# A twelve-layer transformer kernel: the 64-wide-head attentions as one flow over eight batches

## The chip, the cores and the metric

The kernel runs on one core of a Trainium2 chip, in one launch. The time is device time in microseconds from the start of the program to its end, the median of three runs. A core has five engines with an instruction queue each: TensorE (PE; its weight loads are listed as PEld), VectorE (DVE), ScalarE (ACT), GpSimd (POOL) and SyncE (SP), which issues most DMAs. Each engine takes its queue in order; semaphores are the only thing that orders work between engines. Everything here is float32 apart from the masks.

## The reference, cut to what matters

The input `x` is (8, 256, 256): eight batches of 256 tokens of width 256. Twelve layers are added to it one after another, `x = x + layer(layernorm(x))`. Four of them are attentions with heads 64 wide, and only these are touched:

```
# layers 4 and 7: 16 heads, keys and values from ctx (8, 256, 192)
q = split(h @ Wq); k = split(ctx @ Wk); v = split(ctx @ Wv)     # 16 heads x 64
out = softmax(q k^T / 8) v;   x = x + merge(out) @ Wo + bo
# layer 9: 16 heads, keys and values from h, causal mask, no bias; adds h too
x = x + h + merge(softmax(mask(q k^T / 8)) v) @ Wo
# layer 10: 8 heads, keys and values from ctx
```

The other layers are attentions with heads 16 or 32 wide (0, 1, 3, 5, 6), a channel mixer (2) and two mixtures of experts (8, 11). They run one after another, each closed by a barrier of all engines.

## The kernel before, in words

`program` (L1583 and below) calls, for each layer, `weights` (which starts the load of the next layer's weights, L281) and then `attention` or another function. X, the running sum, stays in SBUF.

`attention` is a loop over four pairs of batches. Each turn of the loop is one block of five instruction streams and ends in `clear` (L207), a barrier of all engines that also sets the semaphores to zero. A turn goes in stages.

- Projections, in the order of `Prep.steps`. TensorE computes q (L795), k (L798) and v (L805), for both batches of the pair at once, in groups of 512 columns, into a ring of eight PSUM banks. DVE (L948, L975) and ACT (L726, L712) copy them to SBUF. In layers 4, 7 and 9 that is 96 matmul instructions (a float32 product is two), in layer 10 it is 48. The context `cT` comes by one DMA per pair (L648).
- Steps, `s` = 0 to 15 (layer 10: 0 to 7) and three more to drain. A step is one pair of heads of one batch. At step `s` TensorE computes the scores of step `s` (L832, preceded in layer 9 by two matmuls that lay down the mask, L825) into two banks out of four, so that two steps' scores can stand side by side; it transposes the probabilities of step `s-1` (L849, eight instructions, six under the causal mask); it multiplies the transposed probabilities of step `s-2` with the values (L889); and it transposes a block of broadcast reciprocal sums (L897) made by POOL (L685).
- DVE in a step: two maxima (L1016), one of the two copies of the transposed probabilities (L1023), the reciprocal of the sums (L1029), and the multiplication of the raw output by the transposed reciprocals (L1053). ACT in a step: four exponentials with their sums (L743), the other transposed copy (L752), the copy of the raw output (L760). So the probabilities are not normalized; the output is.
- The output product (L858) of each batch, 32 matmuls in layers 4, 7 and 9, stands once in the middle of the steps and once at the end. DVE adds it to X together with the residual that POOL prepared (L661, L1043).
- The layer normalization for the next pair (`norm_ahead`, L338: statistics L317, root L293 to L311, application L334) is put into five of the last steps on DVE, ahead of the maxima of that step. The root part is one piece of some 2.8 us. The transposes of the normalized `h` (L568) and their copies (L578, L587) come near the end of the turn.

The order on each engine is the order in which the code emits. There is no planner.

Of the kernel before, what the change touches and what calls it, by code (L numbers as in the profile page):

```python
# [18 lines left out]
NPAIR = B // 2  # L19
TT = 2 * S // P  # L20
KD = D // P
BANK = 512
EPS = 1e-5
# [81 lines left out]
class Core:  # L105


    def __init__(self, nc, ctx, dram):
        self.nc, self.dram = nc, dram

        def sb(name, shape, dt=F32):
            return ctx.enter_context(nc.sbuf_tensor(name, shape, dt))
# [31 lines left out]
        self.ident = sb("ident", [P, P])  # L144
        self.identb = sb("identb", [P, P], BF16)
        self.mask = {m: sb(f"mask_{m}", [P, 2, S], BF16) for m in ("causal", "window")}
        self.before = sb("before", [P, 2, S])
        self.iota = sb("iota", [P, P])
        self.first8 = sb("first8", [P, NE, NE])
# [8 lines left out]
        def sem(name):  # L158
            return ctx.enter_context(nc.semaphore(name))


        self.ctx_in = sem("ctx_in")
        self.stats = sem("stats")
        self.root_step = sem("root_step")
        self.gate_exp = sem("gate_exp")
# [5 lines left out]
        self.scores_ready = sem("scores_ready")  # L171
        self.negmax_ready = sem("negmax_ready")
        self.probs_ready = sem("probs_ready")
        self.pT_ready = sem("pT_ready")
        self.pT_copied_v = sem("pT_copied_v")
        self.pT_copied_a = sem("pT_copied_a")
# [11 lines left out]
        self.scattered = sem("scattered")  # L188
        self.stored = sem("stored")
        self.loop_sems = (self.ctx_in, self.stored)  # L190
        self.loop_count = 28
        self.x_in = sem("x_in")
        self.x_rest = sem("x_rest")
        self.consts = sem("consts")
# [19 lines left out]
def constants(k):  # L214

    nc = k.nc
    with nc.Block() as block:
# [7 lines left out]
        @block.vector  # L225
        def _(dve):
            dve.wait_ge(k.x_in, 16)
            for part in range(5):
                norm_ahead(k, dve, lambda t: k.X[:, 0, t, :], part)

        @block.gpsimd
        def _(pool):
# [31 lines left out]
            for n in range(2):  # L264
# [3 lines left out]
            nc.gpsimd.affine_select(out=k.mask["window"][:], in_=k.mask["causal"][:], compare_op=ALU.is_ge,  # L268
                                    fill=MASKED, base=P - 1, pattern=[[-P, 2], [1, S]],
                                    channel_multiplier=-1).then_inc(k.consts, 1)  # L270
    k.clear()


# [16 lines left out]
MAGIC = float(0x5F3759DF)  # L290
# [42 lines left out]
def norm_apply(k, dve, src, dst, t):  # L333
    k.nc.vector.tensor_scalar(dst[:, t, :], src, k.mv[:, t, 0:1], k.rstd[:, t:t + 1],  # L334
                              ALU.subtract, ALU.mult).then_inc(k.h_ready, 1)


def norm_ahead(k, dve, src, part, done=0, roots=0):  # L338


    if part < 2:
        for t in (2 * part, 2 * part + 1):
            norm_stats(k, dve, src(t), t)
    elif part == 2:
        norm_root(k, dve, done, roots)
    elif part < 5:
        for t in (2 * part - 6, 2 * part - 5):
            norm_apply(k, dve, src(t), k.h, t)


class Prep:
# [17 lines left out]
    def bank(self, n):  # L369
        return (n - len(self.steps)) % 8  # L370

    def copied(self, n, engine):

        return sum(1 for s in self.steps[0:n] if s[2] == engine)
# [680 lines left out]
        k.clear()  # L1055


def mixer(k, layer, out):

    nc = k.nc  # L1060
    wr, wk, wv = (k.w(layer, n, MIX).rearrange("p (c n) -> p c n", c=KD) for n in ("wr", "wk", "wv"))
# [5 lines left out]
    r = k.O[:, :, D:2 * D]  # L1067
# [505 lines left out]
    k.clear()  # L1573


OTHER = {2: mixer, 8: composed, 11: capacity}
ORDER = list(range(LAYERS))


def program(nc, dram, out):  # L1580
    with ExitStack() as ctx:
        k = Core(nc, ctx, dram)
        constants(k)  # L1583
        for n in ORDER:
            weights(k, n)
            if n in ATTN:
                attention(k, n)
            else:
                OTHER[n](k, n, out)

# [99 lines left out]
```

## Time and profile before

| | us |
|---|---|
| median of 3 runs (lowest, highest) | 3870.96 (3868.8, 3872.2) |
| the profiled execution, its own time | 3869.87 |
| its span | 3868.1 |
| PE busy | 3321.1 (86%) |
| PEld (weight loads) busy | 1979.3 (51%) |
| DVE busy | 1724.6 (45%) |
| ACT busy | 1382.7 (36%) |
| POOL busy | 333.3 (9%) |

Matmuls are pipelined and their ends are modelled, so the durations of neighbours overlap and the busy time of PE is not its work: how far apart two starts are tells more. In a timeline a row is one instruction, or several of one line merged: start, duration from the first's start to the last's end, engine, line, operation, output and inputs, shape, count, and in brackets the idle time of the engine just before with what ended it. The PEclk column is the granted TensorE clock as a share of full speed.

### The profile page before, as it was taken

The numbers are of one execution on the slowest core, as the hardware profiler recorded it, in microseconds if no ns is written. First come the engines' busy times: TensorE is split into PE (matmuls) and PEld (weight loads), VectorE is DVE, ScalarE is ACT, GpSimd is POOL, SyncE is SP. The second block draws the span as 40 slices with busy tenths as digits, with TensorE's granted clock in tenths as the row PEclk, the third lists the DMA queues.
The fourth block names the chain that finished last, engine by engine and source line by source line (L and its number), as shares of the span: only waits on it lengthen the run. The fifth ranks groups of instructions, "written<-read, shape, count | busy, mean of one in ns | idle before, by whom it ended". The sixth has DMA issues, their size and how long they took to land. (4 is left out here: it accounts for less than half of the span.)

```text
span 3868.1 us, 49901 instructions
## 1 busy us (share of the span) xinstructions
PE 3321.1 (86%) x16800; PEld 1979.3 (51%) x16860; DVE 1724.6 (45%) x4389; ACT 1382.7 (36%) x4676; POOL 333.3 (9%) x728
## 2 busy tenths in 40 slices
PE   7998868878999988789999999899999999972994
PEld 4555544444555555455555555564555555541663
DVE  5665573354433454446545433336433444442002
ACT  4554422223433443246544433300333443420110
POOL 1000001010000000000001000000000110113003
PEclk9999985688999996579999999999999999985997
DMA  1000000000000000010000000210000000022112
GB/s 47 0 0 17 8 21 40 0 0 16 1 4 4 4 14 1 0 45 0 0 26 5 0 4 4 116 80 3 21 0 0 0 6 5 4 107 116 55 55 76
DMA packets 18571, 87.50 MB, mean 23 GB/s; under 512 B 2286, under 2 KB 10701, under 8 KB 15040
## 3 DMA queue, kind: packets, MB, share of 16 engines
q1 hardware_dynamic: 15424, 79.03, 5.4%
q0 software_dynamic: 3072, 7.50, 0.7%
q8 instruction: 42, 0.69, 0.1%
q14 instruction: 33, 0.27, 0.0%
HBM read 72.74 MB, written 14.68 MB: 23 GB/s over the span
## 5 line engine op out<-in xcount | busy, mean ns | idle before, releaser
L743 ACT ACTIVATE Pb<-ps,nm 128x256 f32<-128x256 f32 (+1 forms) x1664 | 724.7, 448 | 765.2 <-DVE nm L1016 665.5
L1016 DVE TENSOR_REDUCE nm<-ps 128x2 f32<-128x512 f32 (+1 forms) x896 | 523.0, 627 | 143.5 <-PE ps L832 140.4
L849 PE MATMUL ps<-ident,Pb 128*128 128x128 f32 x2944 | 475.2, 290 | 110.9 <-ACT PT L752 52.2
L849 PEld LDWEIGHTS ps<-ident,Pb 128*128 128x128 f32 x2944 | 318.8, 144 | 296.4 <-ACT Pb L743 168.6
L832 PE MATMUL ps<-work 64*128 64x256 f32 (+3 forms) x3328 | 447.5, 390 | 0.0
L889 PE MATMUL ps<-PT,work 128*64 128x256 f32 (+3 forms) x3328 | 427.3, 377 | 2.0
L795 PE MATMUL ps<-hT,arena 128*128 128x512 f32 (+1 forms) x576 | 289.4, 664 | 69.8 <-PEq L207 67.6
L832 PEld LDWEIGHTS ps<-work 64*128 64x128 f32 (+1 forms) x3328 | 271.6, 193 | 147.1 <-issue 87.3
L685 POOL COPY rexp<-rs 128x128 f32<-128x128 f32 x560 | 150.5, 297 | 2276.9 <-DVE rs L1029 2276.9
L743 ACT ACTIVATION_READ_ACCUMULATOR Pb<-ps,nm 128x1 f32 x1664 | 338.9, 204 | 0.0
L1053 DVE TENSOR_TENSOR work<-ob,ps 128x256 f32<-128x256 f32 (+1 forms) x288 | 119.1, 414 | 399.7 <-ACT ob L760 379.8
L1023 DVE COPY PT<-ps 128x512 f32<-128x512 f32 (+2 forms) x448 | 263.5, 588 | 13.4 <-PE ps L849 12.6
L889 PEld LDWEIGHTS ps<-PT,work 128*64 128x64 f32 (+1 forms) x3328 | 192.2, 126 | 151.0 <-issue 85.7
L858 PE MATMUL ps<-arena,work 128*128 128x256 f32 x1120 | 261.7, 388 | 2.4 <-DVE work L1053 1.8
L752 ACT ACTIVATE PT<-ps 128x512 f32<-128x512 f32 (+2 forms) x448 | 237.2, 529 | 21.3 <-PE ps L849 21.3
L795 PEld LDWEIGHTS ps<-hT,arena 128*128 128x128 f32 x576 | 121.8, 216 | 224.3 <-issue 223.3
L858 PEld LDWEIGHTS ps<-arena,work 128*128 128x128 f32 x1120 | 211.9, 194 | 34.0 <-DVE work L1053 7.4
L975 DVE COPY work<-ps 128x512 f32<-128x512 f32 x112 | 77.5, 692 | 333.6 <-PE ps L805 333.6
L726 ACT ACTIVATE work<-ps,hm 128x512 f32<-128x512 f32 (+1 forms) x72 | 46.9, 663 | 333.5 <-PE ps L795 308.9
L798 PE MATMUL ps<-cT,arena 96*128 96x512 f32 x352 | 153.8, 592 | 0.0
L805 PE MATMUL ps<-arena,cT 96*128 96x512 f32 (+1 forms) x384 | 153.8, 557 | 0.0
L760 ACT ACTIVATE ob<-ps 128x256 f32<-128x256 f32 (+1 forms) x288 | 113.0, 392 | 79.9 <-PE ps L889 79.9
(245 smaller groups left out, 3467.4 us busy)
## 6 DMA issues: line engine op xcount, KB each, us to landing
work<-moe SPq DMA_DIRECT2D x10, 2048.0 KB, 27.3
arena<-moe SPq DMA_DIRECT2D x6, 2048.0 KB, 13.7
arena<-w SPq DMA_DIRECT2D x2, 4224.0 KB, 13.2
cT<-ctxT SPq DMA_DIRECT2D x16, 384.0 KB, 3.4
arena<-w SPq DMA_DIRECT2D x1, 4096.0 KB, 13.6
xb<-work SPq DMA_DIRECT2D x2, 2048.0 KB, 9.1
Pb<-xb SPq DMA_DIRECT2D x8, 512.0 KB, 4.8
arena<-w SPq DMA_DIRECT2D x2, 1282.0 KB, 5.7
```

Source lines behind the costliest of these rows:

```text
L685: nc.gpsimd.tensor_copy(to, rs).then_inc(k.rexp_ready, 1)
L743: nc.scalar.activation(k.Pb[:, s % 2, m, 0:keys], k.ps[:, 2 * (s % 2) + j, q * S:q * S + keys], ACT.Exp, bias=k.nm[:, s, m:m + 1], accum_o ...
L752: nc.scalar.activation(seen(k.PT[:, u % 2, 1, :]), seen(k.ps[:, 5, :]), ACT.Copy).then_inc(k.pT_copied_a, 1)
L795: i = nc.tensor.matmul(out[:, 0:NT], wq[:, m, c * P:(c + 1) * P], k.hT[:, m, 0:NT], start=m == 0, stop=m == KD - 1)
L798: i = nc.tensor.matmul(out[:, 0:NT], wk[:, m, c * P:(c + 1) * P], kv_in[0:kr, m, 0:NT], start=m == 0, stop=m == KD - 1)
L805: i = nc.tensor.matmul(out[:, 0:w], kv_in[0:kr, m, t * P:(t + 1) * P], wv[:, m, c0:c0 + w], start=m == 0, stop=m == KD - 1)
L832: i = nc.tensor.matmul(k.ps[:, 2 * (s % 2) + j, q * S:q * S + keys], k.QT[rows, qc, a * L.TB + q * P:a * L.TB + (q + 1) * P], KT[rows, c, ...
L849: i = nc.tensor.transpose(k.ps[:, 4 + j, o:o + P], k.Pb[:, u % 2, 2 * j + qt, kt * P:(kt + 1) * P], k.ident[:])
L858: i = nc.tensor.matmul(k.ps[:, 7, q * D:(q + 1) * D], OT[:, c, o:o + P], wo[:, c, :], start=c == 0, stop=c == L.NC - 1)
L889: i = nc.tensor.matmul(out, v, k.PT[:, u % 2, j, kt * L.TB:(kt + 1) * L.TB - q0], start=start, stop=stop, skip_group_check=True)
L1016: nc.vector.tensor_reduce(k.nm[:, s, 2 * j:2 * j + L.nt], src, AX.X, ALU.max, negate=True).then_inc(k.negmax_ready, 1)
L1023: nc.vector.tensor_copy(seen(k.PT[:, u % 2, 0, :]), seen(k.ps[:, 4, :])).then_inc(k.pT_copied_v, 1)
```

## The change

Layers 4, 7, 9 and 10 get a function of their own, `flow`. The other layers keep `attention`. `flow` has no loop and no barrier inside the layer. All eight batches run as one series of `GT` steps (64, in layer 10 32), and all is written out.

- A step `g` has, on TensorE: the scores of step `g` into banks 0 and 1 (one pair of banks, which the exponentials of `g-1` must have left); the items of the step's first slot; the transposes of `g-1`; the items of the second slot; the values product of `g-1`. ACT and DVE go through the same slots in the same order.
- An item is a piece of work for another batch: q or k of two chunks of 128 for the 256 tokens of one batch, 512 columns of v for 128 tokens, the four transposes of `h` of one batch, or the output product of 128 tokens. `Flow` places them: during batch `u` the q, k and v of batch `u+1` and the transposes for `u+2`, spread evenly over the slots, and in batches 1 to 4 the two output items of batch `u-1` (from the fifth slot on). Batch 7 has those of batches 4 to 6, and its own come after the last step. The items of batch 0 come before the first step. Items rotate through banks 2, 3 and 7, and are copied by ACT, ACT, DVE in turn; output items are added to X by DVE.
- The probabilities are now scaled: DVE multiplies all four 256-wide blocks of a step by the reciprocal sums, between the transposed copy and the second slot, and the transposes wait for it. The reciprocal's broadcast by POOL, its transposes and the product L1053 are gone. ACT copies the values product straight to `OT`.
- The normalization is cut into seven pieces, spread over the steps of even batches, after the scaling.
- The two matmuls for the mask in layer 9 read a new constant of 384 columns instead of 512. The maxima there are taken over the unmasked columns alone.
- The context comes by one DMA per batch. The bias is added by POOL into X itself.

```diff
@@ constants
+            nc.gpsimd.tensor_copy(k.triangle[:, 0:S], k.mask["causal"][:, 1, :])
+            nc.gpsimd.tensor_copy(k.triangle[:, S:S + P], k.mask["causal"][:, 0, 0:P])
@@ class Flow, placing of the items
+            slots = 2 * self.NSU
+            placed = [(x * slots // len(prep), 0, n, it) for n, (x, it) in enumerate(zip(range(len(prep)), prep))]
+            if late:
+                first = 4
+                placed += [(first + x * (slots - first) // len(late), 1, n, it)
+                           for n, (x, it) in enumerate(zip(range(len(late)), late))]
...
+    def pieces(self, i):
+        return min(7, -(-7 * i // (self.NSU - 1)))
+
+    def bank(self, n):
+        return (2, 3, 7)[n % 3]
@@ def flow, the stream of TensorE
+                    if g:
+                        pe.wait_ge(k.probs_ready, 4 * g)
+                    if masked:
+                        for j in range(2):
+                            nc.tensor.matmul(k.ps[:, j, 0:used], k.identb[:], k.triangle[:],
+                                             start=True, stop=False, skip_group_check=True)
...
+                for n in F_.slot(g, 0):
+                    tensor_item(pe, n)
+                if g:
+                    s = g - 1
...
+                    pe.wait_ge(k.probs_scaled, s + 1)
+                    for j in range(2):
+                        if s:
+                            pe.wait_ge(k.pT_copied_a if j else k.pT_copied_v, s)
+                        for n, (kt, qt) in enumerate(tiles):
+                            m = nc.tensor.transpose(...)
...
+                for n in F_.slot(g, 1):
+                    tensor_item(pe, n)
+                if g:
...
+                    pe.wait_ge(k.pT_copied_v, s + 1)
+                    pe.wait_ge(k.pT_copied_a, s + 1)
+                    (values product: kt outer, j inner)
@@ the stream of ScalarE
+                        act.wait_ge(k.negmax_ready, 2 * g + j + 1)
+                            nc.scalar.activation(probs(g, j, qt), k.ps[:, j, lo:hi], ACT.Exp, ...)
+                for n in F_.slot(g, 0):
+                    scalar_item(act, n)
+                    act.wait_ge(k.pT_ready, 2 * g)
+                    nc.scalar.activation(k.PT[:, (g - 1) % 2, 1, 0:used], k.ps[:, 5, 0:used], ...)
+                for n in F_.slot(g, 1):
+                    scalar_item(act, n)
+                    act.wait_ge(k.av_ready, g)
+                    nc.scalar.activation(OT[u % 4][:, i, :], k.ps[:, 6, 0:S], ACT.Copy)
@@ the stream of VectorE
+                        dve.wait_ge(k.scores_ready, 2 * g + j + 1)
+                            m = nc.vector.tensor_reduce(k.nm[:, g % 16, 2 * j:2 * j + 2], ...)
+                for n in F_.slot(g, 0):
+                    vector_item(dve, n)
+                    nc.vector.tensor_copy(k.PT[:, (g - 1) % 2, 0, 0:used], k.ps[:, 4, 0:used])
+                    dve.wait_ge(k.probs_ready, 4 * (g + 1))
+                    nc.vector.reciprocal(r, k.sums[:, g % 16, :])
+                        m = nc.vector.tensor_tensor(x, x, r.unsqueeze(2).to_broadcast([P, 4, S]), ALU.mult)
+                    m.then_inc(k.probs_scaled, 1)
+                    for piece in range(F_.pieces(i), F_.pieces(i + 1)):
+                        norm_part(dve, u, piece)
+                for n in F_.slot(g, 1):
+                    vector_item(dve, n)
@@ program
-            if n in ATTN:
+            if n in FLOW:
+                flow(k, n)
+            elif n in ATTN:
                 attention(k, n)
```

## Rows read from the trace of the kernel before

**Rows 1.** Windows of layers 4, 7, 9, 10: length, then busy (count) by engine, clock.

```profile
944.40:1441.66 497.26, 465.22 (x2344) 271.49 (x2344) 211.21 (x478) 206.66 (x693) 43.23 (x132) 0.98 0.02 6
1992.52:2486.75 494.23, 462.01 (x2336) 269.42 (x2336) 210.58 (x477) 206.05 (x692) 43.23 (x132) 0.99 0.02 8
2705.66:3185.35 479.69, 450.95 (x2312) 256.93 (x2344) 203.04 (x478) 186.17 (x693) 43.23 (x132) 0.98 0.01 5
3185.35:3451.60 266.25, 238.02 (x1184) 138.39 (x1184) 119.50 (x293) 104.99 (x348) 26.29 (x68) 0.97 0.02 7
```

**Rows 2.** Windows: starts of layers 4, 9, 10, and layer 5 without its start.

```profile
944.40:966.00 21.60, 19.19 (x42) 9.10 (x43) 3.70 (x6) 2.95 (x5) 2.34 (x1) 0.76 0.22 73
2705.66:2727.30 21.64, 19.21 (x42) 9.09 (x43) 3.70 (x6) 2.97 (x5) 2.34 (x1) 0.76 0.28 104
3185.35:3205.20 19.85, 17.45 (x34) 7.65 (x35) 1.56 (x3) 3.59 (x6) 2.35 (x1) 0.83 0.10 28
1466.00:1700.00 234.00, 188.45 (x858) 111.06 (x857) 108.76 (x472) 72.75 (x349) 4.98 (x16) 0.56 0.02 9
```

**Rows 3.** Timeline of one step of layer 4: start, duration, engine, line.

```profile
1141.34 1.28 DVE L1016 TENSOR_REDUCE nm<-ps 128x2 f32<-128x512 f32 x2
1141.40 1.09 PE L889 MATMUL ps<-PT,work 128*64 128x256 f32 x8
1142.12 0.47 ACT L743 ACTIVATE Pb<-ps,nm 128x256 f32<-128x256 f32 x1 [1.15 <-DVE nm L1016]
1142.42 0.44 PE L897 MATMUL ps<-ident,rexp 128*128 128x128 f32 x2
...
1142.79 1.13 PE L832 MATMUL ps<-work 64*128 64x256 f32 x8
...
1143.85 0.66 PE L849 MATMUL ps<-ident,Pb 128*128 128x128 f32 x4
1143.93 0.61 ACT L752 ACTIVATE PT<-ps 128x512 f32<-128x512 f32 x1
1144.41 0.41 ACT L760 ACTIVATE ob<-ps 128x256 f32<-128x256 f32 x1
...
1144.68 0.63 PE L849 MATMUL ps<-ident,Pb 128*128 128x128 f32 x4 [0.18 <-ACT PT L752]
1144.85 0.42 DVE L1053 TENSOR_TENSOR work<-ob,ps 128x256 f32<-128x256 f32 x1 [1.54 <-ACT ob L760]
...
1145.24 0.44 PE L889 MATMUL ps<-PT,work 128*64 128x256 f32 x2
```

**Rows 4.** Timeline over the end of a pair and the start of the next, layer 4.

```profile
1186.77 1.04 PE L568 MATMUL ps<-ident,h 128*128 128x128 f32 x8
...
1187.64 7.07 PE L858 MATMUL ps<-arena,work 128*128 128x256 f32 x32
...
1196.82 15.70 PE L795 MATMUL ps<-hT,arena 128*128 128x512 f32 x32 [2.10 <-PEq L207]
...
1196.87 2.34 POOL L661 TENSOR_TENSOR res<-X,arena 128x1024 f32<-128x1024 f32 x1 [11.68 <-POOLq L207]
...
1212.35 13.90 PE L798 MATMUL ps<-cT,arena 96*128 96x512 f32 x32
```

**Rows 5.** Timeline of one step of layer 9, TensorE alone.

```profile
2760.80 0.88 PE L889 MATMUL ps<-PT,work 128*64 128x256 f32 x8
...
2761.61 0.44 PE L897 MATMUL ps<-ident,rexp 128*128 128x128 f32 x2
...
2762.41 0.93 PE L832 MATMUL ps<-work 64*128 64x128 f32 x8
...
2763.26 0.88 PE L849 MATMUL ps<-ident,Pb 128*128 128x128 f32 x6
```

**Rows 6.** Groups of DVE by form, whole span: count, busy and mean ns, idle.

```profile
L1193 DVE TENSOR_TENSOR Pb<-res 128x1024 f32<-128x1024 f32 x1 | 1.2, 1226 | 0.0
L317 DVE BATCH_NORM_STATS2 st<-X 128x6 f32 x192 | 69.4, 411 | 0.0
```

More of the change, by code:

```diff
@@ L146, in __init__ @@
         self.mask = {m: sb(f"mask_{m}", [P, 2, S], BF16) for m in ("causal", "window")}
+        self.triangle = sb("triangle", [P, 3 * P], BF16)
         self.before = sb("before", [P, 2, S])
@@ L162, in __init__ @@
         self.ctx_in = sem("ctx_in")
+        self.ctx_odd = sem("ctx_odd")
         self.stats = sem("stats")
@@ L173, in __init__ @@
         self.probs_ready = sem("probs_ready")
+        self.probs_scaled = sem("probs_scaled")
         self.pT_ready = sem("pT_ready")
@@ L190, in __init__ @@
         self.loop_sems = (self.ctx_in, self.stored)
-        self.loop_count = 28
+        self.loop_count = 30
         self.x_in = sem("x_in")
@@ L1055, in attention, with __init__, slot, copied @@
         k.clear()
+class Flow:
+    def __init__(self, L):
+        self.NSU = L.H // 2
+        self.GT = B * self.NSU
+        self.items = []
+        self.at = {}
+        self.prologue = 0
+        turn = 0
+        for u in range(-1, B):
+            prep = []
+            if u < 0:
+                prep += [("hT", 0, 0), ("hT", 1, 0)]
+            if u + 1 < B:
+                prep += [("q", u + 1, c) for c in range(0, L.nch, 2)]
+                prep += [("k", u + 1, c) for c in range(0, L.nch, 2)]
+                prep += [("v", u + 1, (t, c)) for t in range(2) for c in range(0, L.NV, BANK)]
+            if 0 <= u and u + 2 < B:
+                prep += [("hT", u + 2, 0)]
+            late = []
+            if 1 <= u <= B - 4:
+                late = [("o", u - 1, q) for q in range(2)]
+            if u == B - 1:
+                late = [("o", v, q) for v in range(B - 4, B - 1) for q in range(2)]
+            slots = 2 * self.NSU
[4 more added lines that the diff above has]
+                           for n, (x, it) in enumerate(zip(range(len(late)), late))]
+            if prep and prep[-1][0] == "hT":
+                placed[len(prep) - 1] = (slots - 1, 0, len(prep), prep[-1])
+            placed.sort(key=lambda e: e[0:3])
+            for slot, _, _, (kind, v, c) in placed:
+                engine = "v"
+                if kind != "o":
+                    engine = "aav"[turn % 3]
+                    turn += 1
+                where = -1 if u < 0 else u * slots + slot
+                self.at.setdefault(where, []).append(len(self.items))
+                self.items.append((kind, v, c, engine))
+        self.last = []
+        for q in range(2):
+            self.last.append(len(self.items))
+            self.items.append(("o", B - 1, q, "v"))
+    def slot(self, g, half):
+        return self.at.get(2 * g + half, []) if g < self.GT else []
+    def pieces(self, i):
+        return min(7, -(-7 * i // (self.NSU - 1)))
+    def bank(self, n):
+        return (2, 3, 7)[n % 3]
+    def copied(self, n, engine):
+        return sum(1 for s in self.items[0:n] if s[3] == engine)
+    def ends(self, kinds, u):
+        return max(n for n, s in enumerate(self.items) if s[0] in kinds and s[1] == u) + 1
@@ L1573, in capacity @@
     k.clear()
+FLOW = (4, 7, 9, 10)
 OTHER = {2: mixer, 8: composed, 11: capacity}
```

283 lines of the change are left out of this document (added).

## The prediction

> **What bounds the kernel now.** I read the windows of the four layers first. Layers 4, 7, 9 and 10, the ones the change rewrites, take 497.3, 494.2, 479.7 and 266.3 us, 1737.4 of the span of 3868.1 us [rows 1]. Nothing else of the kernel changes except two small copies at the start. In these windows TensorE's matmul column is busy 1616 of 1737 us, 93%, and DVE, ACT and POOL are all under 45%. Taken at its word, that says TensorE is the bound and only 121 us can be had.
>
> The timeline of one step of layer 4 says otherwise [rows 3]. A step (one pair of heads of one batch) repeats every 3.84 us, the distance between the two L889 starts. From start to start TensorE's parts take: values times probabilities (L889) 1.02 us until L897; the two transposes of the reciprocals 0.37 until L832; the scores 1.06 until the first L849; the eight transposes 0.66 and 0.63, broken by a wait for ACT. Eight transposes in a row cost less: L568 to L858 is 0.87 [rows 4]. So 3.3 us of each 3.84 are work as TensorE can do it, and of that 0.37 goes with the change. What sets 3.84 is a loop through two in-order queues: DVE's maxima start at 1141.34, ACT's exponentials at 1142.12, ACT's copy L752 at 1143.93, L760 at 1144.41, DVE's L1053, which had waited 1.54 us, at 1144.85, and the next maxima right behind it. TensorE waits inside that loop.
>
> The Trainium skill (Perfetto Trace Analysis, Identifying the Most-Contended Engine) says that matmul busy time is no measure of headroom and that the weight-load share is. This trace agrees: weight loads are 271.5 of 497.3 us, 55%, in layer 4 [rows 1]. By the matmul column the gain could not pass 121 us plus the removed transposes; by the weight-load share no such ceiling stands. My sum below uses neither.
>
> The rest of a pair of batches (123 us, four to a layer) has TensorE alone: 96 projection matmuls of 512 columns, the output products, the barrier (2.10 us idle before L795), and a slow start: 15.70 us for 32 matmuls where the same number next to it takes 13.90, so 1.8 us are lost to the clock [rows 4]. Projections and softmax are never in flight together. That is the slack the change goes for.
>
> **The change, part by part.**
>
> *Matmuls.* The projections keep their columns, but q and k are cut per batch: eight matmuls of 256 columns for four of 512. From (7.07-0.38)/31 a 256-wide one takes 0.216 us in a row, from (13.90-0.59)/31 a 512-wide one 0.43 [rows 4], so an item is 1.73 or 1.72 us. An output item of layers 4, 7 and 9 has 16 of them, 3.46 us; of layer 10, 8, 1.73 us. The skill (Perfetto Trace Analysis, Optimizing Tensor Performance) says larger matmuls are more efficient, which speaks against the cut; the rows put it at 0.01 us an item, under 3 us in all. The 0.37 us of reciprocal transposes go from each of the 224 steps (64 in three layers, 32 in layer 10).
>
> *A step with an item on each side.* Scores 1.06, item 1.73, transposes 0.87, item 1.73, values 1.02, and about 0.15 for entering and leaving full-height matmuls (the scores to L849 gap is 0.09 over their streaming): **6.56 us**. L568 to L858 shows that full-size groups follow each other without a gap.
>
> *Does the softmax hide in it?* From the scores' start at 0: maxima at 1.2, exponentials 0.78 later at 2.0, their end and ACT's next slot 1.81 later at 3.8, an item copy there 0.55 (L752 to L760 is 0.48 for the same size), then ACT's transpose copy 0.61 (L752), visible at 5.0. TensorE needs it at 5.5. Slack 0.5 us [rows 3]. DVE: maxima to 2.4, item or transpose copy to 4.5, then the new multiplication of the probabilities, 1024 columns, 1.23 us by L1193 [rows 6], done at 6.0; TensorE needs it only in the next step. A piece of the normalization (two statistics 0.7, or root steps up to 1.3) and an item copy 0.65 end by 7.7, when the next maxima are due. So DVE has hardly any room in the steps with root pieces and about 0.5 in others. L1053, L760's place in the loop and POOL's copies go; the normalization no longer stands in one piece ahead of the maxima.
>
> *Steps short of items* are set by the loop scores, maxima, exponentials, ACT copy, values, which the change leaves in: 1.06+0.1+0.78+1.81+0.67+1.02 = **5.45 us**, longer than the old 3.84, because scores have one buffer now, not two. With an ACT copy in the first slot it is 6.0, with only the first slot filled the transposes' copy (0.9 us) is open to view: 5.64. I take 5.7 for one item. An output item alone: 1.06+0.06+3.46+0.87+0.9+1.02 = 7.37.
>
> *Layer 4, 64 steps,* by the placement rule: 34 with two items, 223.0; 8 with one, 45.6; 6 with only a transposition of h, 33.0; 4 with projection and output in one slot, 9.1 each, 36.4; 4 with output and projection on two sides, 8.3 each, 33.2; in the last batch 2 empty, 10.9, and 6 with one output item, 44.2. Sum 426.3. Ahead of them: block and barrier 2.6, h transposed and copied 2, twelve items 20.7. Behind them: transposes, copy, values, evacuation 3.4, two output items 6.9, addition and barrier 1.8: 12.1.
>
> *The cold start* stays once per layer. The granted clock was 0.76 over the first 21.6 us of layers 4 and 9 and 0.83 over the first 19.9 of layer 10 [rows 2]: 5.2, 5.2 and 3.4 us lost; for layer 7 I take the 1.8 of a pair. Three such starts and barriers a layer go.
>
> So layer 4: 426.3+25.3+5.2+12.1 = 468.9; layer 7: 465.5.
>
> *Layer 9.* Scores with the mask: the mask is now 384 columns twice, from the 0.53 before L832 some 0.42, plus 0.86 to L849; six transposes 0.65 (6 by 0.109, the pace of L568), values 0.81 (L889 to L897) [rows 5]. A full step is 1.28+3.46+0.65+0.15+0.81 = 6.35; loop steps 5.0 to 5.3 by the same reckoning, output steps 7.0, 8.0 and 8.7. In layer 4's order of kinds: 215.9+42.4+30+34.8+32+10+42 = 407.1, plus 25.3, 5.2 and 12: 449.6.
>
> *Layer 10,* 32 steps: 16 full 105.0; 2 with one item 11.4; 2 short 11.0; 6 with three items 8.3 each 49.8; 4 with output and h 5.7 each 22.8; 2 empty 10.9; 210.9. Ahead 2.6+2+10.4+3.4, behind 8.6: 237.9.
>
> *Costed at nothing:* the context loads (two batches ahead, no wait for more than one shows now), the two POOL copies at the start (behind DVE's first normalization), POOL's bias additions (one per pair beside 50 us of steps), the longer program. Their bounds are 0 and, if each of the 16 POOL additions of 2.34 us [rows 4] held DVE for its full length, 37 us, most of it in slack.
>
> *Sum:* 468.9+465.5+449.6+237.9 = 1621.9 against 1737.4: 115.5 less. I add 0.1 us a step for waits that land late (the rows show 0.17 or 0.18 us idle at two of TensorE's five changes), 22.4 us. Change -93.1 against the profiled execution's 3869.9, which is 1.1 below the median shown: 3776.8, and **3778 us** on the median's footing. From both sides: without the allowance 3756 (3777.9-22.4), and with short waits of the loop overlapping the items better than I reckon, another 25 less; with the 0.5 us slack not there, see the first rival.
>
> **Rivals.**
>
> *The ACT and DVE queues hold TensorE in full steps too.* For: the slack is 0.5 us, and the copies stand in program order behind four exponentials. Against: DVE and ACT were 42% busy in layer 4 [rows 1], and the parts above add up to 4.6 to 5.2 us of a full step for DVE. Price: 0.4 us in the 118 full steps, 47 us: 3825.
>
> *The loop's short steps matter little* because work carries over from full ones: 106 steps that I priced 0.5 us or more above their matmuls' time. At 0.5 us each, 3778-53 = 3725.
>
> *The clock.* The slower case. Empty and one-item steps leave TensorE idle for up to 2.5 us where the step shown has one of 0.4 (four transposes fill 0.44 of the 0.83 between the two L849 rows). If the granted clock falls there as in layer 5, where it is 0.56 while the matmul column is 80% busy [rows 2], the full steps behind run at half rate. TensorE would be the bound, so each 1% of mean clock costs about 16 us; from 0.98 the gain of 92 us is gone at 0.92, and at 0.90 the time is 3910. For: each short pause at a pair's end now costs clock. Against: layer 4's steps hold 1.00 with more transposes and fewer matmuls than the new ones.
>
> *It doesn't overlap:* an item's matmuls and the softmax run after one another because an item waits for its bank. Three banks rotate and a copy is 0.7 of 1.73 us, so this needs a copy late by a whole item. It would give about the time of before, 3870.
>
> **How the numbers follow.** Forecast 0.50, first rival 0.20, short steps cheap 0.14, clock 0.09 (slower in nearly all of it), no overlap 0.07 (0.03 same, the rest on either side). Faster by over 0.2% (7.7 us, what a measurement here can tell) 0.87, same 0.03, slower 0.10. The range runs from the second rival to past the first: 3715 to 3850; beyond it lie the clock and the no-overlap cases above and a little below.
>
> **What would show it.** Layers 4 and 7 at 465 to 470 us, layer 9 near 450, layer 10 near 238. A full step of layer 4 at 6.6 to 6.7 us from scores to scores, with no wait before the values product; if that wait shows with ACT's copy as releaser, the first rival has it. Last-batch steps of 7.4 us and empty ones of 5.5. The multiplication at 1.2 us with nobody waiting for it. The granted clock at 0.98 or more in the four windows; below 0.95 my sum is wrong. If the steps are right and a layer is off, the head or tail of the flow is mis-sized.

## The result, and the profile after

The changed kernel takes 3748.27 us (median; 3744.82 to 3750.64) against 3871.17 us before, run beside it: a ratio of 0.9683, 95% interval 0.9666 to 0.9699. That is 123 us less; 93 less were forecast (3778 us, range 3715 to 3850). Its profiled execution took 3747.46 us with a span of 3745.6, 122.5 under the span before.

First the four layers, as windows between the issues of the weight loads, with the columns of [rows 1]:

```profile
940.50:1406.51 466.01, 431.02 (x2464) 303.27 (x2464) 257.97 (x467) 222.42 (x710) 9.41 (x4) 0.99 0.02 7
1952.34:2421.00 468.66, 432.93 (x2464) 304.21 (x2464) 257.98 (x467) 222.53 (x710) 9.42 (x4) 0.99 0.03 9
2638.47:3089.31 450.84, 420.08 (x2464) 298.34 (x2464) 227.05 (x659) 201.84 (x710) 9.41 (x4) 0.98 0.02 6
3089.31:3328.70 239.39, 222.31 (x1248) 155.56 (x1248) 142.56 (x291) 112.90 (x358) 9.41 (x4) 0.97 0.03 8
```

| | before | forecast | after |
|---|---|---|---|
| layer 4 | 497.3 | 468.9 | 466.0 |
| layer 7 | 494.2 | 465.5 | 468.7 |
| layer 9 | 479.7 | 449.6 | 450.8 |
| layer 10 | 266.3 | 237.9 | 239.4 |
| the four | 1737.4 | 1621.9, and 22.4 of allowance | 1624.9 |
| the rest of the span | 2130.7 | unchanged | 2120.7 |

In layer 4 the weight loads went from 55% to 65% of the window (303.27 of 466.01), while the matmul column went from 93.6% to 92.5%. Its idle time hardly moved: over the four layers the windows less the busy time leave 121 us before and 119 us after, and the busy time fell by 110 us, close to the whole gain of 112.5. So the gain did not come out of the idle time in that column. A large part of it can be named. The two transposes of reciprocals took 0.37 us of a step [rows 3], 83 us of TensorE's work in 224 steps, and they are gone. No run here puts them back, so how the 112.5 us divide between work taken away and time better filled is an estimate, 83 to 30, and not shown.

TensorE in layer 4 after the change, the answer to [rows 3]: a full step, a step with an item in the second slot only, and the beginning of the next.

```profile
989.34 1.14 PE L1393 MATMUL ps<-work 64*128 64x256 f32 x8
990.40 1.99 PE L1256 MATMUL ps<-cT,arena 96*128 96x256 f32 x8
992.24 1.04 PE L1408 MATMUL ps<-ident,Pb 128*128 128x128 f32 x8
993.11 1.88 PE L1261 MATMUL ps<-arena,cT 96*128 96x512 f32 x4
994.92 1.08 PE L1423 MATMUL ps<-PT,work 128*64 128x256 f32 x8
995.94 1.13 PE L1393 MATMUL ps<-work 64*128 64x256 f32 x8
997.00 1.09 PE L1408 MATMUL ps<-ident,Pb 128*128 128x128 f32 x8
997.93 1.88 PE L1261 MATMUL ps<-arena,cT 96*128 96x512 f32 x4
1000.39 1.08 PE L1423 MATMUL ps<-PT,work 128*64 128x256 f32 x8 [0.58 <-ACT PT L1364]
1001.40 1.14 PE L1393 MATMUL ps<-work 64*128 64x256 f32 x8
```

From scores (L1393) to scores the full step is 6.60 us and no row in it has idle time. The short step is 5.46 and ends in a wait of the values product (L1423) for ScalarE's copy. How the loop closes is seen in a step that holds only the transposes of `h`, all engines:

```profile
1008.11 0.38 ACT L1371 ACTIVATE work<-ps 128x256 f32<-128x256 f32 x1 [0.43 <-PE ps L1423]
...
1009.06 1.09 PE L1408 MATMUL ps<-ident,Pb 128*128 128x128 f32 x8
1009.16 1.29 DVE L1447 TENSOR_REDUCE nm<-ps 128x2 f32<-128x512 f32 x2 [1.54 <-PE ps L1393]
...
1009.88 0.48 ACT L1357 ACTIVATE Pb<-ps,nm 128x256 f32<-128x256 f32 x1 [1.39 <-DVE nm L1447]
...
1011.69 0.61 ACT L1364 ACTIVATE PT<-ps 128x512 f32<-128x512 f32 x1
1011.85 0.18 DVE L1459 RECIPROCAL rs<-sums 128x4 f32<-128x4 f32 x1 [0.80 <-ACT Pb L1357]
1012.06 1.23 DVE L1469 TENSOR_TENSOR Pb<-Pb,rs 128x1024 f32<-128x1024 f32 x1
1012.44 1.08 PE L1423 MATMUL ps<-PT,work 128*64 128x256 f32 x8 [1.86 <-ACT PT L1364]
```

The transposes are done at 1010.15; ScalarE's copy of them starts at 1011.69, behind the four exponentials. The values product waits 1.86 us for it, and the next scores stand behind that product.

The steps of layer 4 (64 steps, so 63 distances), from the first weight load of the scores to the next (us, a batch to a line):

```
4.72  6.61  5.95  6.61  6.60  5.47  6.59  5.47
6.61  6.60  9.18  6.61  6.60  8.32  6.59  5.47
6.61  6.61  9.18  6.61  6.60  8.32  6.59  5.47
6.61  6.61  9.18  6.61  6.60  8.32  6.59  5.47
6.61  6.61  9.18  6.61  6.60  8.32  6.59  5.47
6.61  6.61  5.73  6.61  6.60  5.47  6.59  5.47
6.61  6.04  6.61  5.95  6.61  5.96  6.59  5.95
5.47  5.68  8.82  7.45  7.45  7.45  7.45
```

Most of it repeats to 0.01 us. The 5.68 and the 8.82 in the last line do not belong to the pattern. They are the second of two empty steps, each with a wait of 2.3 us, and the step behind it. From 1348.00 to 1351.40 the granted clock is 0.50, the lower of its two levels (the half clock in what follows). Layer 7 has the same order of work and one more slow step, 8.25 us in place of 6.61. It stands behind a single step that waited 1.86 us:

```profile
2193.16 1.08 PE L1423 MATMUL ps<-PT,work 128*64 128x256 f32 x8 [1.86 <-ACT PT L1364]
2194.17 1.83 PE L1393 MATMUL ps<-work 64*128 64x256 f32 x8
```

```profile
2194.50:2197.90 3.40, 3.40 (x13) 2.30 (x10) 1.38 (x3) 1.30 (x6) 0.00 (x0) 0.50 0.00 0
```

Over the four layers such steps cost some 13 us, an estimate from their excess over the same steps elsewhere.

### The profile page after: what moved, and what is told of

Same layout as the page of the kernel before. It is cut to its first block and busy times, and to the rows that moved or that the text cites. A ratio compares the mean times of both kernels' runs of the same rounds, so it can differ in the third digit from the quotient of the medians.

```text
span 3745.6 us, 48639 instructions
## 1 busy us (share of the span) xinstructions
PE 3199.0 (85%) x17264; PEld 2098.8 (56%) x17292; DVE 1865.3 (50%) x4547; ACT 1438.5 (38%) x4738; POOL 215.5 (6%) x282
## 5 line engine op out<-in xcount | busy, mean ns | idle before, releaser
L1423 PE MATMUL ps<-PT,work 128*64 128x256 f32 (+1 forms) x1792 | 232.8, 380 | 102.6 <-ACT PT L1364 101.8
L1447 DVE TENSOR_REDUCE nm<-ps 128x2 f32<-128x512 f32 x320 | 206.2, 686 | 218.8 <-PE ps L1393 218.4
L1067 DVE TENSOR_REDUCE nm<-ps 128x2 f32<-128x512 f32 (+1 forms) x448 | 236.2, 571 | 118.2 <-PE ps L883 116.6
L1393 PE MATMUL ps<-work 64*128 64x256 f32 (+1 forms) x1792 | 246.1, 394 | 0.0
L1423 PEld LDWEIGHTS ps<-PT,work 128*64 128x64 f32 x1792 | 118.1, 137 | 221.8 <-issue 195.0
L1249 PE MATMUL ps<-hT,arena 128*128 128x256 f32 x896 | 222.3, 395 | 0.8 <-ACT hT L1291 0.8
L1393 PEld LDWEIGHTS ps<-work 64*128 64x128 f32 x1792 | 157.5, 190 | 95.4 <-issue 84.5
L883 PE MATMUL ps<-work 32*128 32x256 f32 (+1 forms) x1536 | 206.3, 389 | 0.0
L1469 DVE TENSOR_TENSOR Pb<-Pb,rs 128x1024 f32<-128x1024 f32 x160 | 196.0, 1225 | 5.5
L940 PE MATMUL ps<-PT,work 128*32 128x256 f32 (+1 forms) x1536 | 192.1, 370 | 0.0
L1357 ACT ACTIVATION_READ_ACCUMULATOR Pb<-ps,nm 128x1 f32 x896 | 181.6, 203 | 0.0
## 6 DMA issues: line engine op xcount, KB each, us to landing
arena<-w SPq DMA_DIRECT2D x1, 4096.0 KB, 12.4
```

What stands on the lines that cost most here:

```text
L883: i = nc.tensor.matmul(k.ps[:, 2 * (s % 2) + j, q * S:q * S + keys], k.QT[rows, qc, a * L.TB + q * P:a * L.TB + (q + 1) * P], KT[rows, c, ...
L1067: nc.vector.tensor_reduce(k.nm[:, s, 2 * j:2 * j + L.nt], src, AX.X, ALU.max, negate=True).then_inc(k.negmax_ready, 1)
L1249: i = nc.tensor.matmul(out[:, x * S:(x + 1) * S], wq[:, m, (c + x) * P:(c + x + 1) * P], k.hT[:, m, a * S:(a + 1) * S], start=m == 0, stop ...
L1357: nc.scalar.activation(probs(g, j, qt), k.ps[:, j, lo:hi], ACT.Exp, bias=k.nm[:, g % 16, m:m + 1], accum_out=k.sums[:, g % 16, m:m + 1]).t ...
L1393: m = nc.tensor.matmul(k.ps[:, j, lo:hi], QT[a][rows, i, qt * P:(qt + 1) * P], KT[a][rows, i, 0:hi - lo], start=not masked, stop=True, ski ...
L1423: m = nc.tensor.matmul(k.ps[j * L.dh:(j + 1) * L.dh, 6, q0:S], V[u % 2][:, kt, (2 * i + j) * L.dh:(2 * i + j + 1) * L.dh], k.PT[:, s % 2, ...
```

## The experiments

Every kernel was timed beside the kernel before, in turn on the same chip. Theory, before they ran: a step is the sum of TensorE's parts where both slots are full, and the loop scores, maxima, exponentials, transposed copy, values where they are not; the gain is the projections laid into the softmax's time. Rivals: TensorE's work alone sets the time whatever the order; or the barriers, loops and slow starts that went are the gain. A third was not tested: that most of the gain is the 83 us of reciprocal transposes that left TensorE. All the variants of the changed kernel leave these transposes out.

**1. Both items ahead of the transposes.**

```diff
+            placed = [(slot - slot % 2, b, n, it) for slot, b, n, it in placed]
```

> The changed kernel with the second slot of every step moved into the first, so both items stand before the transposes and nothing stands between the transposes and the values product. Theory (the placing on two sides hides the transposed copies): a two-item step goes from 6.61 us to about 7.45, as the last batch's steps with one long item in the first slot already take; 118 such steps plus 12 with three items and a few short ones: +110 us, 3855 to 3865. Rival 1 (TensorE's work alone sets the steps, order is free): unchanged, 3748 within 5. Rival 2 (the gain came from the barriers and loops that went): unchanged too.

3870.78 us, ratio to before 1.0014 (0.9996 to 1.0032). The whole gain is gone. A full step is 7.45 us, the number expected. The first full step with its copies, TensorE and the two copying engines:

```profile
1010.73 1.14 PE L1394 MATMUL ps<-work 64*128 64x256 f32 x8
1011.80 3.70 PE L1262 MATMUL ps<-arena,cT 96*128 96x512 f32 x8
...
1015.34 1.04 PE L1409 MATMUL ps<-ident,Pb 128*128 128x128 f32 x8
...
1015.98 0.69 DVE L1456 COPY PT<-ps 128x512 f32<-128x512 f32 x1 [2.79 <-PE ps L1409]
1016.41 0.60 ACT L1365 ACTIVATE PT<-ps 128x512 f32<-128x512 f32 x1 [0.28 <-PE ps L1409]
...
1017.15 1.08 PE L1424 MATMUL ps<-PT,work 128*64 128x256 f32 x8 [0.78 <-ACT PT L1365]
1018.17 1.13 PE L1394 MATMUL ps<-work 64*128 64x256 f32 x8
```

TensorE waits 0.78 us behind the transposes for the copies. Nothing stands there any more to cover them. The total is 122.5 us above the changed kernel where 107 to 117 were expected. Both rivals said "unchanged" and fall: every barrier is still gone and TensorE's work is the same. So neither the missing barriers nor the work taken from TensorE shows in the time unless the items are placed well. What either is worth by itself this run does not tell.

**2. All items of a batch in one slot.**

```diff
+            placed = [(slot if it[0] == "hT" or u < 0 else 2, b, n, it) for slot, b, n, it in placed]
```

> The changed kernel with all q, k, v and output items of a batch in one slot, the first of its second step; everything else, barriers gone included, as changed. Theory (overlap is the whole gain, and the single pair of score banks costs without it): seven of eight steps at 5.47 us (5.09 in layer 9), the lump at 1.73 us an item: layers 4 and 7 about 104 us longer each, layer 9 97, layer 10 46, in all 4090 to 4110, slower than the kernel before. Rival 2 (the gain came from the barriers, loops and slow starts that went): still faster than the kernel before, under 3850.

4266.43 us (2 runs), ratio 1.1046 (1.0976 to 1.1116). Slower than before, as expected, but 160 us more than reckoned. The short steps did not keep to 5.47 us; in layer 4 they took anything from there to 7.3. In them a mean granted clock of 0.83 shows, and the same eight score matmuls take 1.78 us where they took 1.13.

```profile
1000.00:1035.00 35.00, 23.92 (x143) 15.49 (x140) 21.55 (x44) 15.25 (x55) 2.35 (x1) 0.83 0.00 1
```

```profile
998.49 1.98 PE L1424 MATMUL ps<-PT,work 128*64 128x256 f32 x8 [2.30 <-ACT PT L1365]
1000.39 1.78 PE L1394 MATMUL ps<-work 64*128 64x256 f32 x8
1002.10 1.09 PE L1409 MATMUL ps<-ident,Pb 128*128 128x128 f32 x8
1005.50 1.98 PE L1424 MATMUL ps<-PT,work 128*64 128x256 f32 x8 [2.30 <-ACT PT L1365]
```

**3. The same with the gaps filled,** to tell the clock from queues and waits. In each step without an item four float32 matmuls more, written to a bank that no one reads then; their results are not used.

```diff
+                if not F_.slot(g, 0) + F_.slot(g, 1):
+                    copies(pe, sum(len(v) for w, v in F_.at.items() if w <= 2 * g + 1))
+                    for n in range(4):
+                        nc.tensor.matmul(k.ps[:, 7, 0:S], k.ident[:], k.before[:, 0, :], start=True, stop=True, ...)
```

> The kernel with all items in one slot (4266 us), and in each step without an item four more float32 matmuls of 256 columns on TensorE, whose result nothing reads, between the transposes and the values product: 1.73 us of work in a gap of 1.9 us. In the kernel without them the steps took 5.5 to 7.1 us at a granted clock of 0.83. Theory (the gaps cost the clock, and the clock the steps): with the gaps filled the steps go to 5.5 us and the whole is faster though TensorE does more, 4100 to 4150. Rival (the steps vary from queues and waits, not from the clock): as slow or slower, 4266 or more.

4095.4 us (2 runs), ratio 1.0587 (1.0566 to 1.0609): 171 us faster by doing more. Nearly every empty step is 5.46 or 5.47 us, at full clock:

```profile
994.00:1027.00 33.00, 29.39 (x197) 20.99 (x195) 23.88 (x53) 16.27 (x56) 2.02 (x1) 1.00 0.02 7
```

```profile
1001.54 1.08 PE L1429 MATMUL ps<-PT,work 128*64 128x256 f32 x8 [0.57 <-ACT PT L1365]
1002.55 1.13 PE L1394 MATMUL ps<-work 64*128 64x256 f32 x8
1003.62 1.09 PE L1409 MATMUL ps<-ident,Pb 128*128 128x128 f32 x8
1004.55 1.89 PE L1417 MATMUL ps<-before,ident 128*128 128x256 f32 x8
1007.01 1.08 PE L1429 MATMUL ps<-PT,work 128*64 128x256 f32 x8 [0.57 <-ACT PT L1365]
```

So my arithmetic for experiment 2 (4090 to 4110 us) was right but for the clock, and the clock is the mechanism of the prediction's slower rival, there where six steps in a row are empty. In the changed kernel short steps come singly or in twos, and the clock fell behind some of them only.

**4. More work for VectorE.**

```diff
+                    if not masked:
+                        x = k.Pb[:, g % 2, :, :]
+                        nc.vector.tensor_tensor(x, x, k.ones[:, 0:4].unsqueeze(2).to_broadcast([P, 4, S]), ALU.mult)
+                        (and a semaphore step)
```

> The changed kernel with one more multiplication of 1024 columns (by ones) on VectorE in each of the 160 unmasked steps, 1.2 us and a semaphore step each, 200 us of VectorE in all. Theory (VectorE has 0.5 to 1.5 us to spare in a full step and its scaling is needed only in the next one): +10 to +30 us, from the steps with root pieces. Rival (VectorE binds the changed kernel, the first rival of the prediction): +150 to +200 us.

3771.47 us, ratio 0.9774 (0.9727 to 0.982): 23 us more than the changed kernel for some 196 us of VectorE work (160 by 1.226). In layer 4 full steps stay at 6.61 but for a handful of 7.0 to 7.3 in the batches that carry the normalization and three of 8.25. These three are the clock: the trace's clock record has the half clock at the start of each, as at the one in layer 7 of the changed kernel. The first rival of the prediction, as far as it was VectorE's, falls.

**5. The normalization in one piece.**

```diff
-        return min(7, -(-7 * i // (self.NSU - 1)))
+        return 7 if i > self.NSU // 2 - 1 else 0
```

> The changed kernel with all seven pieces of the normalization in one step of each even batch (the fourth, in layer 10 the second), 5.8 us of VectorE in a row. Theory (VectorE has 0.5 to 1 us to spare in such a step, beyond that the next maxima are late and with them the step's exponentials): 3 to 4 us for each of 16, some of it absorbed where the next step has room: +40 to +60 us, 3790 to 3810. Rival (VectorE's lateness is absorbed by TensorE's items): within 10 us of 3748.

3804.5 us, ratio 0.9824 (0.9808 to 0.984): 56 us more, 3.5 for each of the 16. The maxima are late, ScalarE waits 5.17 us for them, and the values product behind it 3.07:

```profile
991.72 1.28 DVE L1447 TENSOR_REDUCE nm<-ps 128x2 f32<-128x512 f32 x2
992.43 0.47 ACT L1357 ACTIVATE Pb<-ps,nm 128x256 f32<-128x256 f32 x1 [5.17 <-DVE nm L1447]
...
995.48 1.08 PE L1423 MATMUL ps<-PT,work 128*64 128x256 f32 x8 [3.07 <-ACT PT L1364]
```

**6. One layer alone.**

```diff
-FLOW = (4, 7, 9, 10)
+FLOW = (10,)
```

> Only layer 10 runs as one flow, layers 4, 7 and 9 as before. Theory (the layers' gains add, and the 10 us that layers 3 and 5, untouched, came out shorter are the TensorE clock's, not the change's): layer 10 at 239 to 240 us, the whole 27 us under the kernel before, 3844, give or take what the clock does in layers 3 and 5 (365.9 and 252.1 us before, 360.8 and 247.0 after). Rival (the new constants and semaphores make layers 3 and 5 faster): layers 3 and 5 at 361 and 247 us, the whole near 3834.

3842.08 us, ratio 0.9946 (0.992 to 0.9972): 26 us less, where 27 were expected, with an interval from 11 to 31. Layer 10's gain comes without the other three; no run has those without it. Layers 3 and 5, which run the old `attention` in every kernel here:

```profile
577.35:938.16 360.81, 288.21 (x1384) 161.59 (x1384) 165.12 (x452) 104.29 (x209) 34.70 (x44) 0.74 0.03 12
1434.17:1689.03 254.86, 201.42 (x912) 121.59 (x912) 117.38 (x518) 76.62 (x364) 4.99 (x16) 0.57 0.02 5
```

Layer 3 is the short 361 here, layer 5 the long 255. Over the thirteen profiles layer 3 is 366 four times (the kernel before, experiments 1 and 7, and the kernel "both together" below) and 361 nine times. Layer 5 is anything from 243.5 to 258.2 us in twelve of them, with no relation to what was changed, and 235 in experiment 7, whose edit is in `attention` itself. The long layer 3, in the kernel before:

```profile
578.50:944.40 365.90, 292.48 (x1384) 162.94 (x1384) 165.12 (x452) 104.30 (x209) 34.67 (x44) 0.73 0.03 12
```

The same 1384 matmul instructions are busy for 4.3 us more, while VectorE's and ScalarE's sums agree within 0.1 us: the difference is in TensorE alone. Both layers run at a granted clock well under full. By the clock records layer 3 is at the half clock for 194.5 us in each of the four long profiles and for 184.2 us in the nine short ones. Those 10.3 us at half speed account for the 5.1 us. Why it is one or the other no experiment was aimed at. The same spread is in the whole time: of 19 executions of the kernel before, taken beside experiments 1, 2, 4 and 6, five took 3843.5 to 3847.3 us at a mean granted clock of 0.907, the others 3864.6 to 3873.8 at 0.899 to 0.902.

**7. What set a step before.** The kernel before with one exchange on ScalarE, the raw output's copy ahead of the transposed one.

```diff
+                    (if u = s-2 ends a chunk) nc.scalar.activation(k.ob[...], k.ps[:, 6, 0:L.TB], ACT.Copy)
                     nc.scalar.activation(seen(k.PT[:, u % 2, 1, :]), seen(k.ps[:, 5, :]), ACT.Copy)
-                    (if u = s-2 ends a chunk) nc.scalar.activation(k.ob[...], k.ps[:, 6, 0:L.TB], ACT.Copy)
```

> The kernel before with one exchange: ScalarE copies the raw output (L760) ahead of the transposed probabilities (L752). Theory (a step of 3.84 us is set by the loop maxima, exponentials, L752, L760, VectorE's product L1053, next maxima, and not by TensorE): L752 leaves the loop, 0.48 us off, steps of 3.4 to 3.5 us in layers 4, 7 and 10, a little less off in 9; about 0.4 us in some 190 steps, and a little in the narrow-head layers: 3780 to 3800. Rival (TensorE, 93% busy in those layers, is the bound): 3868, unchanged.

3819.46 us, ratio 0.9872 (0.9856 to 0.9889): 54 us under the kernel before beside it. The distances from scores to scores over a pair of batches in layer 4, the kernel before and then this one (us; 16 steps):

```
4.46 3.76 3.48 3.48 3.48 3.79 3.84 3.84 3.84 4.49 11.68 3.48 3.48 3.98
4.46 3.76 3.48 3.48 3.48 3.48 3.48 3.48 3.48 3.78 10.92 3.48 3.48 3.78
```

(The first two steps' scores follow each other at once and count as one start.) The 3.84 us steps are 3.48 now, as expected. But only four steps of sixteen had taken 3.79 or 3.84; five took 3.48 before as well. In those VectorE's products (L1053 at 1129.48 and 1133.32) already stood 3.84 us apart while TensorE's steps were 3.48 apart: with two steps' scores in its banks TensorE ran ahead of the loop for a while, and then had to wait for it. In a step of this run TensorE has no idle time:

```profile
1136.56 0.44 PE L897 MATMUL ps<-ident,rexp 128*128 128x128 f32 x2
1136.93 1.13 PE L832 MATMUL ps<-work 64*128 64x256 f32 x8
1137.22 0.39 ACT L753 ACTIVATE ob<-ps 128x256 f32<-128x256 f32 x1
1137.48 0.62 ACT L759 ACTIVATE PT<-ps 128x512 f32<-128x512 f32 x1
1137.64 0.42 DVE L1053 TENSOR_TENSOR work<-ob,ps 128x256 f32<-128x256 f32 x1 [1.06 <-ACT ob L753]
...
1137.99 1.09 PE L849 MATMUL ps<-ident,Pb 128*128 128x128 f32 x8
1138.09 1.29 DVE L1016 TENSOR_REDUCE nm<-ps 128x2 f32<-128x512 f32 x2
1138.88 0.47 ACT L743 ACTIVATE Pb<-ps,nm 128x256 f32<-128x256 f32 x1 [0.78 <-DVE nm L1016]
1139.02 1.09 PE L889 MATMUL ps<-PT,work 128*64 128x256 f32 x8
```

Nothing in TensorE's work changed, so the loop through ScalarE and VectorE did bound the steps of 3.84 us. The steps of 3.48 are TensorE's own, in both kernels. That is why the total fell by less than I wrote, 54 for 70 to 90. Layers 4, 7, 9 and 10 gave 12.4, 11.1, 13.6 and 1.5 us, 39 in all. In layer 4 a pair gains 0.31 and three times 0.36 in those four steps and 1.7 in three others (4.49, 11.68 and 3.98 before). Most of the remaining 15 us lie in layer 5, 17 us shorter in this profile. It runs the edited function too, and by the spread told above its share cannot be put down to the exchange.

**8 to 11. Towards a better placing.** The short steps' loop first: both transposed copies on VectorE.

```diff
-                    nc.scalar.activation(k.PT[:, (g - 1) % 2, 1, 0:used], k.ps[:, 5, 0:used], ACT.Copy)
+                    dve.wait_ge(k.pT_ready, 2 * g)
+                    nc.vector.tensor_copy(k.PT[:, (g - 1) % 2, 1, 0:used], k.ps[:, 5, 0:used])
```

> The changed kernel with both copies of the transposed probabilities on VectorE, one after the other, none on ScalarE. Theory (a step short of items is set by scores, maxima, exponentials, ScalarE's copy, values): the copy no longer stands behind the exponentials, so a short step with an item only in the second slot or none goes from 5.47 us to about 4.85, where the wait for the exponentials of the step takes over; steps with items only in the first slot grow by 0.5 us, since two copies follow one another behind the transposes; full steps stay at 6.6. In all -10 to +5 us, 3740 to 3753. Rival (the short step is set by something else, the scaling or the output copy): it stays at 5.47.

3737.13 us, ratio 0.9665 (0.9649 to 0.9681). Short steps are 4.81 or 4.82 us for 5.47, as expected; those with an output item alone in the first slot 7.71 for 7.45, half of the 0.5 expected. Both say that ScalarE's copy closed the loop. Full steps stay at 6.60 or 6.61 (two of 6.70 in layer 4) with 0.6 us less for ScalarE in each, so ScalarE does not bound them either. And the slow steps are gone: from the first scores of layer 4 to its end the granted clock is 1.00, though short steps, single and in twos, stand where they stood. The total is 3 us under the range that I wrote. In this profile the four layers gave 22 us and layer 5 took back 8, so the sum is a gain at the edge of what can be told from the changed kernel.

Then the outputs in empty second slots:

```diff
-                placed += [(first + x * (slots - first) // len(late), 1, n, it) ...]
-                placed[len(prep) - 1] = (slots - 1, 0, len(prep), prep[-1])
+                if self.NSU == 8:
+                    where = (5, 15) if len(late) == 2 else (5, 7, 9, 11, 13, 15)
+                else:
+                    where = (7, 7) if len(late) == 2 else (1, 3, 3, 5, 5, 7)
+                placed += [(x, 1, n, it) for n, (x, it) in enumerate(zip(where, late))]
+                placed[len(prep) - 1] = (slots - 2, 0, len(prep), prep[-1])
```

> The changed kernel with the output items put into second slots that were empty (layers 4, 7, 9: slots 5 and 15 of batches 1 to 4 and the odd slots from 5 on in the last batch, h's transposes one slot earlier; layer 10: slot 7, and 1, 3, 3, 5, 5, 7 in the last batch). Theory: nothing open behind the transposes and short steps filled; in layer 4 9.18 to 8.3, 8.32 to 5.5, 5.47 to 7.0 us in each of four batches, and 7.45 to 6.6 in six steps of the last: -14 us for layers 4 and 7, -13 for 9, -5 for 10; 3703 within 8. Rival (TensorE's work alone sets the time): unchanged, 3748.

3689.78 us, ratio 0.9528 (0.9506 to 0.9551), 58 us under the changed kernel and 5 below the range expected. Batches 1 to 4 of layer 4 take 53.8 us for 55.97, with the steps at 8.33, 5.47 and 6.99 as expected; the last steps 6.56 for 7.45. The layers gave 13.9, 15.3, 11.6 and 8.5 us, 49 in all for the 46 expected. The profiled execution, at 3695.51 us, lies 52 under that of the changed kernel; the other 3 are layer 5, at 243.5 us in this profile.

Both together:

> Both of the above together. With no output item alone in a first slot any more the price of the two serial copies falls away and the short steps' gain stays: 3690 to 3700. If VectorE has no room for 0.6 us more in full steps with root pieces, 3705 to 3715.

3676.35 us, ratio 0.9502 (0.9486 to 0.9518). That is below what I expected at its best (3690). VectorE has the room.

And lone items of a first slot moved to the second:

```diff
+            taken = [e[0] for e in placed]
+            if u >= 0:
+                placed = [(e[0] + 1, *e[1:]) if e[0] % 2 == 0 and taken.count(e[0]) == 1 and e[0] + 1 not in taken
+                          else e for e in placed]
```

> The kernel with both copies on VectorE and outputs in second slots (3676 us), and lone items of a first slot moved to the second. Theory: such a step goes from 5.97 or 6.14 to 4.82 us, six in each of layers 4, 7 and 9, two in layer 10: -23 us, 3648 to 3660. Rival (the short steps' clock or VectorE takes it back): 3670 or more.

3658.28 us (3656.63 to 3660.58), ratio 0.9451 (0.9435 to 0.9467). This is the fastest kernel of the study, 90 us under the changed one and 215 under the one before. Its layers take 437.6, 438.5, 423.4 and 225.7 us, 212 less than before; in layers 4 and 7 a step with a single projection item is 4.81 to 4.83 us. Only here do the four layers give more than the matmul column of the kernel before and the removed transposes would have allowed together, 121 and 83 us.

## Why the prediction was right, and where it was off

**What bounds the kernel now.** Right for the step that was read, and only in part for the layer. Experiment 7 shows the loop through two queues in the steps of 3.84 us. But the prediction says that a step repeats every 3.84 us, and in a pair of layer 4 only four of sixteen do (3.79 or 3.84); five take 3.48, TensorE's own time. With the loop shortened the four layers lost only 39 us of 1737. So TensorE's sequence of work bounded most of them before the change, and the reading of the matmul column that the prediction sets aside (121 us and the removed transposes at most) would not have been wrong for this change: it gave 112.5. The error did not reach the forecast, because the sum is added up from the parts of the new steps and takes only the windows' lengths from the old ones.

**The full step.** 6.56 us forecast, 6.61 measured. **Short steps** 5.45 and 5.47; one item in the first slot 5.64 or 6.0 and 5.73 or 5.95; three items 9.1 and 9.18; output, then projection 8.3 and 8.32; output alone 7.37 and 7.45. Layer 9's full step 6.35 and 6.39. These came from start-to-start distances in a trace that had no such step. They are the part of the prediction that was tested and held.

**The price of a missing cover.** The 0.9 us of copies left open behind the transposes, which the prediction used for steps short of a second item, is what experiment 1 pays in every step: 0.84 us, and the whole gain.

**The layers.** 1624.9 us where the parts added up to 1621.9. The small difference is partly luck, since two errors cancel.

The heads, from the start of a layer to its first scores, were over-priced: 24.96, 25.92, 25.96 and 15.17 us, 92.0 in all, for 106.5. The slow start took about 1.7 us in each, where 5.2, 1.8, 5.2 and 3.4 had been put in, as the granted clock was 0.93 (layer 10: 0.89) there.

```profile
940.50:965.46 24.96, 23.21 (x89) 17.11 (x89) 2.94 (x5) 5.56 (x9) 2.35 (x1) 0.93 0.20 64
```

The steps and tails took 17.5 us more than the parts: some 13 in the steps at the half clock, and about 5 from 0.04 or 0.05 us in each of the 118 full steps.

**The term that was off is the allowance** of 0.1 us a step for late waits, 22.4 us. Its reason did not hold: it rested on short idle times in the old step, and in the new full step TensorE waits for nothing. Steps and tails did overrun by 17.5 us, but chiefly by the clock and not by late waits, and the heads gave back 14.5 of it. With that allowance on top the four layers were forecast 19.4 us too long. The other 10 us of the difference of 30 lie in layers I called unchanged: layer 3 went from 365.9 to 360.8 and layer 5 from 252.1 to 247.0. Experiment 6 and the spread over all profiles show that such differences come without the change.

**The rivals.** ACT and DVE as the bound of full steps: refuted for VectorE by experiment 4, and for ScalarE by the first kernel of 8 to 11, with both copies on VectorE, whose full steps did not get shorter. Short steps cheaper: refuted, they cost what the loop says. No overlap: refuted. The clock: its mean is as before in this kernel (0.97 to 0.99 in the four windows; 0.98 or more was forecast), and it still costs some 13 us in single steps. Where short steps stand in a row it is large, as experiments 2 and 3 show. My chance of 0.09 was for a danger that the placing avoids for the most part. Not among the rivals, and not tested, is that the gain is chiefly the 83 us of transposes taken from TensorE, though they are a term of the sum.

## What to carry to other kernels

Add up start-to-start distances for the engine that looks full, and look for the loop through the other queues that sets the period; a busy matmul column cannot tell you which of the two it is. Do this for a whole round and not for one step: here the step that was picked was one of four in sixteen. Count the work that a change takes from the fullest engine apart from what it overlaps. Interleaving pays only where the filler covers a particular wait: the same items on one side of the transposes gave nothing and on both sides 3%, so name the wait, price it, and give each slot with an open wait something before doubling up elsewhere. And move a copy out of the queue of the longest operation if the next product waits for it: one exchange of two ScalarE copies was worth 39 us in these layers of the old kernel.

## What the runs showed of the hardware

- Gaps of 2.3 us in each 5.5 us step, six steps in a row, went with a mean granted clock of 0.83 over 35 us and with eight score matmuls in 1.78 for 1.13 us (experiment 2). With 1.9 us of matmuls in each gap it was 1.00 over 33 us, and 171 us came back in all (experiment 3).
- A single gap can do it too, and does not always: in layer 7 of the changed kernel the half clock came once behind a full step and a step with a wait of 1.86 us, and behind the same two steps of the other batches it did not. With short steps 0.66 us shorter (the first kernel of 8 to 11) it did not come in the steps of layer 4 at all.
- With full-height matmuls on either side, eight transposes of 128 columns take 0.87 us from start to start, 0.109 each, and add no changeover. Eight matmuls of 256 columns that take 1.73 us in a row took 1.84 behind the scores (64 rows, 990.40 to 992.24), and four of 512 columns, 1.72 in a row, took 1.81 ahead of the values product (64 columns, 993.11 to 994.92): about 0.1 us for each change.
- A VectorE multiplication of 1024 columns, one input a broadcast, took 1225 ns. The row that the estimate was taken from (1226) is a comparison of two inputs that are both read as broadcasts.
- Two profiles of kernels that agree in the layers up to then can differ by 5 us in layer 3, nearly all of it in TensorE's own busy time, with 10.3 us more at the half clock. A change of a tenth of a per cent can't be read from one profile of this kernel.
